# First stage of a four-stage kernel: a new order of TensorE's products, and the convolution in halves

## The edit

TensorE's part of the inner projection is cut into its four parts c. Parts 0 and 1 of the next batch stand before and behind the router scores; parts 2 and 3 stand in the batch itself, between the transposes of the weights. The next batch's query stands behind the state product, its key behind the step products. The value transposes 2 and 3 move ahead of the energies 2 and 3. VectorE convolves c = 0, 1 and then c = 2, 3, with the first sum of x1 inside the second half; the selection of experts moves from behind the next batch's softmax to the end of the batch. The layernorm reports each tile. ScalarE's Ln writes into DT rather than ZZ, waits for one mark less, and stands behind the copies of projection parts 0 and 1. The loops over batches of TensorE and ScalarE are written out. The diff, its unchanged lines cut:

```diff
--- before.py
+++ after.py
@@ -520,7 +520,7 @@
...
             def sequence_transfers(b, last):
                 if last:
-                    sp.wait_ge(qk_ready, B)
+                    sp.wait_ge(xin_ready, B * DC)
                     sp.wait_ge(bc_stored, 2 * DMA + DMA)
                     first_rows(0)
@@ -538,7 +538,7 @@
...
                     sp.dma_start(bc_dram[ds(b, 1), i * NS:(i + 1) * NS].rearrange("b n l -> (b n) l"),
                                  xdb[i * RG + R:(i + 1) * RG, :]).then_inc(bc_stored, DMA)
-                sp.wait_ge(xn1_ready, b + 1)
+                sp.wait_ge(xn1_ready, (b + 1) * T)
                 sp.dma_start(xn_dram[ds(b * L, L), :].rearrange("(t p) d -> p t d", p=P),
                              XN1[:]).then_inc(xn1_stored, DMA)
@@ -847,41 +847,61 @@
...
             act.mul(negA[:], negA[:], -1.0).then_inc(small_ready, 1)
-            def copy_xin(b):
-                for c in range(DC):
+            def copy_xin(b, cs):
+                for c in cs:
                     act.wait_ge(xin_ready, b * DC + (c + 1))
                     act.copy(XP[:, c, TAPS - 1:], PS[c][:]).then_inc(xp_ready, 1)
+            def copy_qk(b):
+                for w in range(2):
+                    act.wait_ge(qk_ready, 2 * b + (w + 1))
+                    act.activation(QKT[:, w, :], PS[6 + w][:], ACT.Identity, bias=qkb[:, w:w + 1]).then_inc(qk_copied, 1)
+
             def copy_t(count, dst, i):
...
             def take_scores(b):
-                wait_apart(act, score_ready, b + 1)
-                act.copy(SC[:, ds(b * T, T), :], PS[6][:, 0:T * E].rearrange("p (t e) -> p t e", t=T)
+                act.wait_ge(score_ready, b + 1)
+                act.copy(SC[:, b * T:(b + 1) * T, :], PS[6][:, 0:T * E].rearrange("p (t e) -> p t e", t=T)
                          ).then_inc(score_copied, 1)
             def sequence_act(b, last):
-                act.wait_ge(qk_ready, b + 1)
-                for w in range(2):
-                    act.activation(QKT[:, w, :], PS[6 + w][:], ACT.Identity, bias=qkb[:, w:w + 1]).then_inc(qk_copied, 1)
-                for t in range(2):
+
+                def values(t):
                     copy_t(b * 12 + (t + 1), XNT[:, :, t * P:(t + 1) * P], t)
-                for t in range(T):
+
+                def weights(t):
+                    copy_t(b * 12 + (T + t + 1), ATT[:, :, t * P:(t + 1) * P], t)
+
+                def exp_e(t):
                     act.wait_ge(nneg_ready, b * T + (t + 1))
                     act.activation(PR[:, t, :], PS[6 + t % 2][:], ACT.Exp, bias=nneg[:, t:t + 1],
                                    accum_out=rsum[:, t:t + 1]).then_inc(exp_ready, 1)
-                for t in range(2, T):
-                    copy_t(b * 12 + (t + 1), XNT[:, :, t * P:(t + 1) * P], t)
-                for t in range(T):
-                    copy_t(b * 12 + (T + t + 1), ATT[:, :, t * P:(t + 1) * P], t)
+
+                values(0)
+                values(1)
+                exp_e(0)
+                exp_e(1)
+                values(2)
+                values(3)
+                exp_e(2)
+                exp_e(3)
+                weights(0)
+                weights(1)
+                copy_xin(b, (2,))
+                weights(2)
+                weights(3)
+                copy_xin(b, (3,))
                 act.wait_ge(xh_ready, b + 1)
                 act.wait_ge(u_spilled, b * DMA + DMA)
...
                 act.wait_ge(bc_stored, b * (2 * DMA) + DMA)
                 act.copy(xdb[:], PS[0][0:XW, :]).then_inc(xd_copied, 1)
+                if not last:
+                    copy_qk(b + 1)
                 for t in range(T):
                     copy_t(b * 12 + (2 * T + t + 1), XNT[:, :, t * P:(t + 1) * P], t)
@@ -893,17 +913,15 @@
...
                 if not last:
                     take_scores(b)
-                act.wait_ge(w_ready, b * 2 + 2)
-                act.activation(ZZ[:], XH[:], ACT.Ln).then_inc(ln_ready, 1)
-                if not last:
-                    copy_xin(b + 1)
-
+                    copy_xin(b + 1, (0, 1))
+                act.wait_ge(w_ready, b * 2 + 1)
+                act.activation(DT[:, b], XH[:], ACT.Ln).then_inc(ln_ready, 1)
             act.wait_ge(const_ready, 5)
-            copy_xin(0)
-            with act.Fori(0, B - 1) as b:
-                sequence_act(b, False)
-            sequence_act(B - 1, True)
+            copy_xin(0, (0, 1))
+            copy_qk(0)
+            for b in range(B):
+                sequence_act(b, b == B - 1)
             act.wait_ge(diff_ready, B)
@@ -1100,9 +1118,8 @@
...
                 dve.wait_ge(got, count)
                 for t in range(T):
-                    ins = dve.tensor_scalar(dst[:, t, :], src[:, t, :], mv[:, t, 0:1], rstd[:, t:t + 1],
-                                            ALU.subtract, ALU.mult)
-                ins.then_inc(done, 1)
+                    dve.tensor_scalar(dst[:, t, :], src[:, t, :], mv[:, t, 0:1], rstd[:, t:t + 1],
+                                      ALU.subtract, ALU.mult).then_inc(done, 1)
             def layernorm_x(b):
@@ -1129,20 +1146,25 @@
...
                         row_max(t + 2)
-            def convolve(b):
-                for c in range(DC):
+            def convolve(b, cs, between):
+
+                for c in cs:
                     dve.wait_ge(xp_ready, b * DC + (c + 1))
                     step.mark(dve.tensor_scalar(XH[:, c, :], XP[:, c, TAPS - 1:], convW[:, c, TAPS - 1:TAPS],
                                                 convB[:, c:c + 1], ALU.mult, ALU.add))
                 for j in range(TAPS - 1):
-                    for c in range(DC):
-                        if c == 0:
-                            step.wait()
+                    step.wait()
+                    if j == 1:
+                        between()
+                    for c in cs:
                         ins = dve.scalar_tensor_tensor(XH[:, c, :], XP[:, c, j:j + L], convW[:, c, j:j + 1],
                                                        XH[:, c, :], ALU.mult, ALU.add)
                         if j < TAPS - 2:
                             step.mark(ins)
-                ins.then_inc(xh_ready, 1)
+                if cs[-1] == DC - 1:
+                    ins.then_inc(xh_ready, 1)
+                else:
+                    step.mark(ins)
             def positive_part(b):
@@ -1164,7 +1186,7 @@
...
                 dve.wait_ge(ln_ready, b + 1)
                 step.wait()
-                step.mark(dve.tensor_tensor(DT[:, b], RL[:], ZZ[:], ALU.add))
+                step.mark(dve.tensor_tensor(DT[:, b], RL[:], DT[:, b], ALU.add))
                 step.wait()
                 dve.tensor_tensor(DTU[:, b], DT[:, b], U[:], ALU.mult).then_inc(dt_ready, 1)
@@ -1197,12 +1219,10 @@
...
             def sequence_dve(b, last):
                 softmax(b)
-                if b:
-                    select(b - 1)
-                convolve(b)
-                dve.wait_ge(x1_stored, b * DMA + DMA)
                 def add_x(t):
+                    if t == 0:
+                        dve.wait_ge(x1_stored, b * DMA + DMA)
                     dve.wait_ge(o_ready, b * T + (t + 1))
                     dve.tensor_tensor(X1A[:, t, :], PS[6 + t % 2][:], XB[:, t, :], ALU.add).then_inc(x1_ready, 1)
@@ -1210,7 +1230,8 @@
...
                     return dve.bn_stats(stats[:, t, :], X1A[:, t, :])
-                add_x(0)
+                convolve(b, (0, 1), lambda: None)
+                convolve(b, (2, 3), lambda: add_x(0))
                 add_x(1)
                 measure(0)
@@ -1225,6 +1246,7 @@
...
                     softplus(b)
                     step_sizes(b)
+                    select(b)
             layernorm_x(0)
@@ -1472,12 +1494,21 @@
...
             pe.wait_ge(set_c, len(setup))
-            def in_proj(b):
-                for c in range(DC):
-                    for k in range(CK):
-                        ins = pe.matmul(PS[c][:], inT[:, k, c * P:(c + 1) * P], ctxT[:, k, ds(b * L, L)],
-                                        start=(k == 0), stop=(k == CK - 1))
-                    ins.then_inc(xin_ready, 1)
+            def in_proj(b, c):
+                if b:
+                    pe.wait_ge(abs_ready, b * DC + (c + 1) - DC)
+                for k in range(CK):
+                    ins = pe.matmul(PS[c][:], inT[:, k, c * P:(c + 1) * P], ctxT[:, k, b * L:(b + 1) * L],
+                                    start=(k == 0), stop=(k == CK - 1))
+                ins.then_inc(xin_ready, 1)
+
+            def query_key(b, w):
+                if b:
+                    pe.wait_ge(x1_ready, b * T - 1 + w)
+                for k in range(CK):
+                    ins = pe.matmul(PS[6 + w][:], wqkT[:, w, k, :], ctxT[:, k, b * L:(b + 1) * L],
+                                    start=(k == 0), stop=(k == CK - 1))
+                ins.then_inc(qk_ready, 1)
             def four_transposes(src, i, count):
@@ -1487,35 +1518,24 @@
...
```

(76 more changed lines are left out.)

## The computation

```python
# layer 0: teacher_logits = layernorm(x), teacher_features = ctx
query = jnp.einsum('bnc,dc->bnd', teacher_features, Wq) + bq
key = jnp.einsum('bnc,dc->bnd', teacher_features, Wk) + bk
energy = jnp.einsum('bnd,bmd->bnm', query, key)
attention = jax.nn.softmax(energy, axis=-1)
x_m = jnp.einsum('bln,bmn->blm', teacher_logits, attention)
...
# layer 0, experts: on layernorm(x + x_m)
scores = jnp.einsum('btd,de->bte', x, router_w).astype(jnp.float32)
...
# layer 1: hidden_states = ctx
x = jnp.einsum('bld,ed->bel', hidden_states, in_proj_w)
xc = jax.lax.conv_general_dilated(x, conv_w, window_strides=(1,), padding=[(d_conv - 1, 0)], ...)
x = silu(xc + conv_b[None, :, None])
x_dbl = jnp.einsum('bdl,ed->bel', x, x_proj_w)
dt_low, Bm, Cm = jnp.split(x_dbl, [dt_rank, dt_rank + d_state], axis=1)
dt = jnp.einsum('brl,dr->bdl', dt_low, dt_proj_w)
dt = jax.nn.softplus(dt + dt_proj_b[None, :, None])
```

## The kernel as it stood

| what | value |
|---|---|
| median of three runs | 1578.93 us |
| the profiled execution's own time | 1579.96 us |
| its span in the trace | 1578.2 us |
| TensorE, VectorE, ScalarE, GpSimd busy | 1379.5, 931.9, 708.9, 783.4 us |
| mean granted TensorE clock | 0.929 |
| first stage, 108 to 163 us: TensorE, VectorE, ScalarE busy of 55 us | 46.55, 43.00, 26.60 us |

### Its profile

The page is one execution under the profiler, slowest core; times in us unless marked ns, Lnnn a source line. Parts: engine busy times, 40 slices in busy tenths (PEclk is TensorE's granted clock), DMA queues, the critical chain, the costliest instruction groups (busy, mean ns, idle before and its releaser), DMA issues.

```text
span 1578.2 us, 18797 instructions
## 1 busy us (share of the span) xinstructions
PE 1379.5 (87%) x6077; PEld 1022.7 (65%) x6077; DVE 931.9 (59%) x1188; ACT 708.9 (45%) x1303; POOL 783.4 (50%) x610
## 2 busy tenths in 40 slices
PE   6988872889988989885366999999999999999998
PEld 4544432666665666663365887878787887878786
DVE  2878777899999999996872233242414133241422
ACT  4435443466676766763243333333333333333332
POOL 0000001888888879885622444444544445444442
PEclk9899995699999999998556999999999999999999
DMA  4302352487897888764547800010001000010000
GB/s 110 109 28 80 108 187 86 169 289 252 273 309 246 278 285 275 247 189 162 174 171 275 295 14 0 0 67 1 13 0 40 27 13 0 0 53 0 0 0 27
DMA packets 78955, 191.47 MB, mean 121 GB/s; under 512 B 11544, under 2 KB 16440, under 8 KB 77872
## 3 DMA queue, kind: packets, MB, share of 16 engines
q1 hardware_dynamic: 65584, 157.19, 29.9%
q0 software_dynamic: 6400, 20.98, 4.2%
q10 hardware_dynamic: 6912, 12.59, 2.2%
HBM read 152.71 MB, written 38.01 MB: 121 GB/s over the span
## 4 chain that ended last, share of the span: by engine, by line
PE 57%; DVE 20%; issue 9%; POOL 7%; ACT 5%; DMA 2%; ACTq 0%; SPq 0%; DVEq 0%; POOLq 0%
PE decay L1723 22%; PE bank L1712 21%; DVE decay L1295 8%; POOL S L744 4%; DVE S L1304 3%; PE bank L1522 2%; PE decay L1478 2%; DVE XH L1141 1%; POOL Y L787 1%; PE bank L1542 1%; DMA Y<-expert_rows,pcol 1%; PE bank L1609 1%; PE bank L1582 1%; ACT decay L918 1%; PE bank L1485 1%
## 5 line engine op out<-in xcount | busy, mean ns | idle before, releaser
L1435 DVE CAST HFH<-HF 128x512 fp32r<-128x512 f32 x128 | 59.1, 462 | 496.2 <-ACT HF L1071 496.2
L835 POOL TENSOR_TENSOR W2L<-W2R,W2H 128x512 fp32r<-128x512 f32 x128 | 172.7, 1350 | 347.7 <-ACT W2H L1066 347.7
L744 POOL TENSOR_TENSOR S<-DTU,Bb 128x1024 f32<-128x1024 f32 x128 | 303.1, 2391 | 40.0 <-DVE tile_hot L1286 38.9
L1295 DVE TENSOR_TENSOR_SCAN decay<-decay,S 128x1024 f32<-128x1024 f32 x128 | 292.8, 2288 | 4.3 <-POOL S L744 2.4
L1712 PE MATMUL bank<-XSH,W1H 128*128 128x512 f32 x512 | 202.8, 396 | 4.2 <-POOL W1L L831 4.2
L1723 PE MATMUL decay<-W2H,HFH 128*128 128x512 f32 x512 | 200.5, 392 | 5.3 <-DVE HFL L1437 5.3
L1712 PE MATMUL bank<-XSH,W1L 128*128 128x512 f32 x512 | 202.8, 396 | 0.0
L1712 PE MATMUL bank<-XSL,W1H 128*128 128x512 f32 x512 | 202.3, 395 | 0.0
L1723 PE MATMUL decay<-W2L,HFH 128*128 128x512 f32 x512 | 199.9, 390 | 0.0
L1723 PE MATMUL decay<-W2H,HFL 128*128 128x512 f32 x512 | 199.7, 390 | 0.0
L831 POOL TENSOR_TENSOR W1L<-W1R,W1H 128x512 fp32r<-128x512 f32 x128 | 171.0, 1336 | 49.9 <-ACT W1H L1057 49.9
(11 more groups left out here) (214 smaller groups left out, 2079.7 us busy)
## 6 DMA issues: line engine op xcount, KB each, us to landing
WGU<-in_L_ffn_gate_w SPq DMA_DIRECT2D x48, 384.0 KB, 3.5
WGU<-in_L_ffn_up_w SPq DMA_DIRECT2D x48, 384.0 KB, 4.7
WD<-in_L_ffn_down_w SPq DMA_DIRECT2D x48, 384.0 KB, 4.6
Bb<-bc_rows SPq DMA_DIRECT2D x32, 512.0 KB, 6.5
Cb<-bc_rows SPq DMA_DIRECT2D x32, 512.0 KB, 8.1
expert_rows<-YT ACTq DMA_DIRECT2D x48, 256.0 KB, 4.4
W1R<-in_L_ffn_w SPq DMA_DIRECT2D x6, 1024.0 KB, 13.9
W2R<-in_L_ffn_w SPq DMA_DIRECT2D x6, 1024.0 KB, 14.1
```

Source lines behind the costliest of these rows:

```text
L744: pool.tensor_tensor(S[u % NP][:], DTU[:, ds(b, 1), c, :].to_broadcast([P, PAIR, L]), Bb[j][:], ALU.mult).then_inc(dbu_ready, 1)
L835: pool.tensor_tensor(W2L[f % 2][:], W2R[:, ds(e, 1), f, :].rearrange("p e d -> p (e d)"), W2H[f % 2][:].bitcast(F32), ALU.subtract).then_i ...
L1295: dve.tensor_tensor_scan(flat, flat, S[u % NP][:].rearrange("p i l -> p (i l)"), 0.0, ALU.mult, ALU.add).then_inc(scan_done, 1)
```

## Forecast, written ahead of the run

TensorE's products were taken as the new bound in the first stage. Gains of 2.6 us in each of three rounds, 4.5 in the first batch and 2 at the end, some 14, less 5 for the clock, gave 1570 us, range 1561 to 1579.

## Timing with the edit

Run time stayed within half a per cent, down by 0.27%.

The kernel after takes 1572.19 us (median of 8 runs, 1567.83 to 1580.36), the kernel before 1579.01 us in the same comparison (1572.04 to 1580.61). The ratio is 0.9973, with a 95% interval of 0.996 to 0.9986: faster, by about 4 us by the ratio and 6.8 by the medians. The profiled spans are 1571.6 and 1578.2 us, 6.6 us apart.

What follows compares the result with a forecast made beforehand.

Steps and rivals of the forecast that it cites:

- 4.5 us for the first batch: First stage, first batch: 4.5 us gained, 3.45 from the projection alone, the rest from the softmax's transposes.
- 2 us for tile-wise layernorm marks and the Ln that no longer waits: End of the first stage: 2 us gained, where Ln no longer waits for ND.
- The unbroken products: Attention in each batch: the four products run without the third's 2.68 us wait for the convolution, 14.02 us.
- The chain over ScalarE and VectorE: From state product through Abs, Exp, Ln, DT and DTU: not shortened; VectorE's 3.86 us of idle time is used up.
- the price of TensorE's clock: First stage: TensorE nearly idle some 10 us before the softmax, its products now the bound; 5 us taken off the gain.
- 52.5 us at full clock: Each of three later rounds of the first stage: about 52.5 us at full clock, against 55.1 before.
- my full-clock figure: The forecast length of a new round in the first stage at full clock, about 52.5 us.
- those at risk: Products exposed to TensorE's clock: the attention's third and fourth already took 8.83 us in place of 7.13 after low activity.
- The forecast's way to the other side: Projections and products at half clock add 5 us to each of three rounds; kernel about 1582 us; slower had chance 0.08.
- 55.1 us: A round before the change, taken between the third product's starts at 108.73 and 163.80 us.
- The five terms of the new round: 26 us to first row maximum, 6.7 softmax, 2.6 to first product, 14 products, 3.5 state product: about 52.5 us.
- a gain of 14: First stage: 2.6 us in each of three rounds, 4.5 in the first batch, 2 at the end: some 14 us.

## Review

### Why the prediction was right on the side and half right on the size

**What made the kernel faster.** The main cause is the first batch: only two of its four projection parts stand ahead of its query and key, the other two run inside the softmax. From the first projection to the first state product it took 32.3 us in place of 37.7. With nothing but the four parts put back ahead of the first query, that was 37.8 us again and the kernel took 1578.35 us, as before the change (ratio 0.9994, 0.9976 to 1.0012). I had counted 4.5 us for the first batch; it was 5.5. The first product of the attention starts 18.5 us behind the first projection, before the change 23.7, with the four parts put back 21.4. So 2.9 us are the projection's place; the other 2.3 are the new order of the transposes and the copies of query and key one by one, which no run took out alone; and the products' 13.73 us in place of 14.02 give 0.3. That putting the projection back undid all of it is in part the clock's doing: the attention's products then ran at half clock for their first 5 us and took 16.40 us.

**The end of the stage.** I had counted 2 us for tile-wise layernorm marks and the Ln that no longer waits; the stretch from the last state product to the first scan input went from 43.9 to 42.1, so 1.8. No run took these apart, but the chains do: from the end of ND, a step of the softplus on VectorE, to the first step of the routing it was 3.5 us by way of ScalarE's Ln before and 2.3 by way of VectorE alone after, which gives 1.2; the last router scores, at 3.76 us in place of 4.21, give 0.45; the start of those scores behind the state product hardly moved, 8.5 us before and 8.4 after, so the marks brought next to nothing.

**The unbroken products.** That the third product would no longer wait for the convolution was right: the four take 13.73 us in one piece in every batch, where the last two alone had taken up to 8.83. It needs the halves: with the convolution whole the third product waited 3.31 us, and the kernel took 1598.80 us.

**The chain over ScalarE and VectorE.** The forecast was that Ln would stand behind a copy that waits for the second projection part, and that at full clock the first row maximum would come 26 us after the state product. In the first batch it came 26.1 us after the end of the state product (56.27 to 82.42), in the second 29.5.

**The step that failed: the price of TensorE's clock.** The sum took 5 us off for the whole stage. The three rounds, each forecast at 52.5 us at full clock, should then have come to 162.5 us; they took 169.9, and 168.7 before. Measured:

- The two projection parts and the router scores between them took 1.98, 3.48 and 1.83 us at a granted clock of 1.00 (2.4 GHz) in the first batch, and 3.68, 3.56 and 3.43 in the second, at a mean of 0.68, so for the most part at the lower level, 0.50 (1.2 GHz). That is 3.4 us in each of two rounds, 6.8, on the chain. With Ln ahead of the copies of the projection parts, so that these products were off the chain, these rounds fell from 57.8 and 57.9 to 54.4 and 54.5 us and the kernel to 1566.24.
- Energies 2 and 3 took 3.78 us, at a granted clock of 0.50, in every later batch, after TensorE had waited 6.53 us, against 1.98 in a run in which eight extra products left a wait of 1.38; its first round fell from 54.2 to 52.7, close to my full-clock figure. That is 1.5 us a round, 4.6 in all, by an estimate that takes the other two rounds to be like the first.

Together some 11 us where the forecast had 5. What put the clock down at the projection parts, in some rounds and not in others, with the same products and waits ahead of them, stays open. The Trainium skill's page "TensorE: Matmul & The Clock Gate" says in its section "HAM oscillation — how this bites in real kernels" that a wait can throttle TensorE again, so that the next group of products starts cold; the energies here, 3.78 us behind a wait and 1.98 without it, agree. The products of the attention, which the forecast counted among those at risk, ran at full clock in every batch (13.73 us). The forecast's way to the other side, projections and products at half clock for 5 us in each of three rounds, named the mechanism better than its sum did: the measured cost is some 3.8 us a round, of projections and energies.

**Smaller misses.** I compared with 55.1 us, one interval between two batches. Measured by the state products, the rounds before were 56.7, 56.8 and 55.2, some 3 us more in all, which favoured the change. The five terms of the new round, 26, 6.7, 2.6, 14 and 3.5, add up to 52.8 us and not 52.5, and 5 us more in each of three rounds, set against a gain of 14, ends near 1580 and not 1582.

**The selection of experts.** I saw that it moved ahead of the softmax and charged it in the 26 us, but not that it could stand elsewhere. With it behind the softmax again the rounds were 1.0, 2.2 and 1.7 us shorter and the kernel took 1568.50 us. It is the second thing that ate the gain.

In all: 1570 was forecast and 1572.19 measured; of 9 us of gain 6.8 came by the medians and some 4 by the ratio of 0.9973 (0.996 to 0.9986). What was to come in the rounds didn't. That 1572.19 lies so near 1570 is in part luck: the clock cost some 6 us more than forecast, and the longer rounds before and the larger gain of the first batch made good some 4 of them.

### What to carry to other kernels

Moving products off the chain isn't done until their consumer is looked at: here half of the projection left the chain ahead of the softmax, and a copy of it, queued on ScalarE ahead of an Ln that doesn't need it, put the other half back on. Products on the chain behind a stretch of little TensorE work may run at half clock: price them so, from the slow rows of the trace; and let nothing of the chain queue behind them on another engine. Where a product is moved later, cut its consumer into the same parts.

### What the runs showed that I had not expected

- Extra work made the kernel faster: eight unused products of 128x512 in each of three batches brought the stage from 244.3 to 237.1 us.
- The clock's fall hits different rounds in different runs. With the first projection whole the rounds were 57.9, 54.7 and 57.9 us, in the kernel after 54.2, 57.8 and 57.9, and in each the long ones are those with projection parts of 3.2 to 3.7 us. The kernel after spread over 12.5 us in 8 runs, that with Ln ahead of the copies over 3.2 us in 6 (1565.16 to 1568.33). That the second is steadier because its chain has no projection is likely, but no run shows it.
- With the first batch's whole projection, 7.13 us, ahead of the softmax, the first product came 2.9 us later, and the attention's products behind it took 2.7 us more, 16.40 in place of 13.73.
- ScalarE's table load ahead of Ln cost 1.28 us on the chain: in the first batch the load began at 72.61, as the last copy ended, and Ln at 73.90. The Trainium skill's page "ScalarE: Activation LUTs", section "What ACT_TABLE_LOAD costs", gives 1283 ns for the load and some 1380 ns more for a drain; the load agrees with this case's 1.28, and of a drain nothing shows ahead of this Ln, so here the measurement decides.
